# Four token buffers in the expert blocks, and one logarithm a row with a later skip term in the state-space rows

**Trace summary.** One profiled execution on the slowest core, in us unless ns is written; L12 is line 12 of the kernel. 1 busy time (PEld: TensorE's weight loads), 2 busy tenths in 40 slices (PEclk: granted clock), 3 DMA queues, 4 the chain that ended last, 5 costly groups with the idle time before them and its releaser, 6 DMA issues. The chain is left out here.

```text
span 2714.4 us, 27237 instructions
## 1 busy us (share of the span) xinstructions
PE 2162.9 (80%) x8342; PEld 1125.0 (41%) x8343; DVE 1845.7 (68%) x2475; ACT 973.8 (36%) x1787; POOL 536.0 (20%) x322
## 2 busy tenths in 40 slices
PE   0579999958999788799899997848697967588882
PEld 0245555433634354455455554713232322233331
DVE  8799999941421387688588612249989899638766
ACT  1366666641200133243244321155444443223320
POOL 0100000001126101100100003615555555400000
PEclk9989999988999899899899998969898988789896
DMA  2513223112014434423522214601100110120001
GB/s 89 188 42 125 72 85 110 32 49 87 0 67 181 155 124 168 164 93 117 189 93 93 85 66 173 178 23 32 32 30 30 31 32 31 34 95 11 21 16 31
DMA packets 115021, 221.93 MB, mean 82 GB/s; under 512 B 11760, under 2 KB 28656, under 8 KB 114928
## 3 DMA queue, kind: packets, MB, share of 16 engines
q1 hardware_dynamic: 95216, 152.58, 16.7%
q0 software_dynamic: 19712, 68.17, 7.2%
HBM read 140.89 MB, written 79.82 MB: 81 GB/s over the span
## 5 line engine op out<-in xcount | busy, mean ns | idle before, releaser
L1422 POOL TENSOR_TENSOR v_hC<-v_h,v_c 128x2048 f32<-128x2048 f32 x64 | 295.2, 4612 | 307.7 <-DVE v_h L1637 285.6
L1637 DVE TENSOR_TENSOR_SCAN v_h<-v_dA,bank 128x512 f32<-128x512 f32 x256 | 311.2, 1216 | 30.5 <-ACT v_dA L1573 16.7
L1496 PE MATMUL bank<-v_hC,ident 128*128 128x512 f32 x512 | 262.2, 661 | 4.0 <-POOL v_hC L1422 4.0
L1221 PE MATMUL bank<-wd,hT 128*128 (+1 forms) x480 | 232.9, 623 | 1.1 <-DVE hT L1295 1.1
L1200 PE MATMUL bank<-wg,xgT 128*128 x640 | 209.7, 471 | 16.2 <-DMA wd<-in_WdT 15.6
L1573 ACT ACTIVATE v_dA<-v_delta,v_A 128x512 f32<-128x512 f32 x256 | 163.1, 710 | 158.0 <-DVE v_h L1637 157.9
L1206 PE MATMUL bank<-wu,xgT 128*128 x640 | 202.6, 459 | 0.0
L1641 DVE TENSOR_TENSOR bank<-v_dut,bank 128x512 f32<-128x512 f32 x256 | 171.8, 694 | 21.9 <-PE bank L1478 13.4
L1478 PE MATMUL bank<-v_bcT,ident 128*128 128x512 f32 x128 | 82.8, 734 | 115.8 <-DVE bank L1641 115.1
L1496 PEld LDWEIGHTS bank<-v_hC,ident 128*128 128x128 f32 x512 | 110.9, 217 | 154.8 <-issue 149.5
L1200 PEld LDWEIGHTS bank<-wg,xgT 128*128 128x128 f32 x640 | 122.8, 194 | 115.1 <-issue 65.7
(11 more groups left out here) (300 smaller groups left out, 3802.1 us busy)
## 6 DMA issues: line engine op xcount, KB each, us to landing
Xe_scratch<-zeros SPq DMA_DIRECT2D x16, 1280.0 KB, 11.5
xg<-Xe_scratch SPq DMA_DIRECT2D x80, 256.0 KB, 2.8
Ye_scratch<-ys SPq DMA_DIRECT2D x80, 256.0 KB, 2.0
v_c<-C_scratch SPq DMA_DIRECT2D x64, 256.0 KB, 3.1
wg<-in_WgT POOLq DMA_DIRECT2D x16, 704.0 KB, 6.1
wu<-in_WuT POOLq DMA_DIRECT2D x16, 704.0 KB, 7.2
wkb_f<-in_f SPq DMA_DIRECT2D x32, 256.0 KB, 2.8
wd<-in_WdT POOLq DMA_DIRECT2D x16, 512.0 KB, 7.9
```

The source lines that it names most:

```text
L1221: mm = pe.matmul(ps_y[:], hT[p][0:w, j, :], wd[0:w, bass.ds(par * DW + j * C, C)], start=j == 0, stop=j == len(IJ) - 1)
L1422: pool.tensor_tensor(hC[m % 2][:], h[m % 2][:], ring[m % RING][:].rearrange("p (o t) -> p o t", o=1).to_broadcast([P, NC, T]), ALU.mult).t ...
L1496: mm = pe.matmul(ps_y[c][:], ident[:], hC[m % 2][:, c, :], start=False, stop=n == NS - 1, skip_group_check=True)
L1637: return dve.tensor_tensor_scan(h[m % 2][:, c, :], dA[m % 2][:, c, :], ps_d[c % 2][:], 0.0, ALU.mult, ALU.add)
```

**Starting point.**

| | us |
|---|---|
| median of 3 runs | 2718.12 (2712.49 to 2723.4) |
| the profiled execution | 2715.91 |
| its span in the profile | 2714.4 |
| TensorE busy | 2162.9 (80%) |
| VectorE busy | 1845.7 (68%) |
| ScalarE busy | 973.8 (36%) |
| GpSimd busy | 536.0 (20%) |

**Task.**

```python
# layer 0, feed-forward: four of 16 experts a token
def step(y, ew):
    wg, wu, wd, c = ew
    h = jax.nn.silu(xf @ wg.T) * (xf @ wu.T)
    return (y + h @ wd.T * c[:, None], None)
...
# layer 1, state space
u = conv(xp, conv_w) + conv_b                 # four taps
x_dbl = jnp.einsum('bld,ed->ble', u_bld, xproj_w)
dt, Bm, Cm = x_dbl[..., :r], x_dbl[..., r:r + n], x_dbl[..., r + n:]
delta = jax.nn.softplus(jnp.einsum('blr,dr->bld', dt, dtproj_w) + dtproj_b)
A = -jnp.exp(A_log)
deltaA = jnp.exp(delta[..., None] * A)
deltaBu = delta[..., None] * Bm[:, :, None, :] * u_bld[..., None]
def step(h, inp):
    dA, dBu, c = inp
    h = dA * h + dBu
    y = jnp.einsum('bdn,bn->bd', h, c)
    return (h, y)
...
y = jnp.transpose(ys, (1, 0, 2)) + u_bld * D_skip
```

**Change tried.** The expert blocks get four buffers for loaded tokens, not two, each with its own semaphore; four loads are issued ahead, and block n + 4 is loaded where block n + 2 was. In the state space the softplus of a row leaves exp(-|x|) of its four quarters in the `delta` tile and takes one logarithm over 128x2048, ahead of one sum over 128x2048, where each quarter had a logarithm and a sum. TensorE's next quarter waits for the relu of the last one, not for its sum. The skip term (D times u) is multiplied into the PSUM banks after the second state of a row, not ahead of the first, and the preparation of the next row starts one state later.

```diff
-        b_x, b_tx, b_xt, b_gate, b_gu, b_sl, b_h, b_st = (
-            pair(n) for n in ("b_x", "b_tx", "b_xt", "b_gate", "b_gu", "b_sl", "b_h", "b_st"))
+        b_tx, b_xt, b_gate, b_gu, b_sl, b_h, b_st = (
+            pair(n) for n in ("b_tx", "b_xt", "b_gate", "b_gu", "b_sl", "b_h", "b_st"))
+        UN = 4
+        b_x = [sem(f"b_x{q}") for q in range(UN)]
...
-            xg = [sb(f"xg{s}", [P, C], stack=st) for s in range(2)]
+            xg = [sb(f"xg{q}", [P, C], stack=st) for q in range(UN)]
...
                 @block.sync
                 def _(sp):
-                    def load(n, m, p):
-                        sp.wait_ge(b_tx[p], ZERO + m)
-                        sp.dma_start(xg[p][:], Xe[bass.ds(n * P, P)]).then_inc(b_x[p], 16)
+                    def load(n, m, q):
+                        sp.wait_ge(b_tx[q % 2], ZERO + m)
+                        sp.dma_start(xg[q][:], Xe[bass.ds(n * P, P)]).then_inc(b_x[q], 16)
 
                     def store(n, p):
                         sp.wait_ge(b_ye, ZERO + n + 1)
                         sp.dma_start(Ye[bass.ds(n * P, P)], ys[p][:]).then_inc(b_st[p], 16)
-                    load(0, 0, 0)
-                    load(1, 0, 1)
+                    for q in range(UN):
+                        load(q, 0, q)
 
                     def body(i, base):
 
                         for q in range(UN):
-                            load(i * UN + q + 2, i * (UN // 2) + q // 2 + 1, q % 2)
+                            load(i * UN + UN + q, i * (UN // 2) + q // 2 + 1, q)
                             store(i * UN + q, q % 2)
                             if q >= 2:
...
                 @block.tensor
                 def _(pe):
-                    def turn_x(n, m, p):
-                        pe.wait_ge(b_x[p], ZERO + m * 16 + 16)
+                    def turn_x(m, q, i):
+                        p = q % 2
+                        pe.wait_ge(b_x[q], ZERO + i * 16 + 16)
                         pe.wait_ge(b_xt[p], ZERO + m)
                         for c in range(NC):
-                            mm = pe.transpose(ps_x[p][:, c * P:c * P + P], xg[p][:, c * P:c * P + P], ident[:])
+                            mm = pe.transpose(ps_x[p][:, c * P:c * P + P], xg[q][:, c * P:c * P + P], ident[:])
                         mm.then_inc(b_tx[p], 1)
 
                     def gate(n, m, p, par):
@@ -1239,7 +1239,7 @@
                                 turn_h(*before[:3])
                             up(n, m, p, par)
                             if q < UN - 1 or not last:
-                                turn_x(n + 1, m + p, 1 - p)
+                                turn_x(m + p, (q + 1) % UN, i + (q + 1) // UN)
                             if q or not first:
...
-    v_w, v_soft, v_ln = (sem(n) for n in ("v_w", "v_soft", "v_ln"))
+    v_w, v_soft, v_ln, v_skip = (sem(n) for n in ("v_w", "v_soft", "v_ln", "v_skip"))
...
         du = sb("v_dut", [P, NC, T], stack=st)
         delta = [sb(f"v_delta{j}", [P, NC, T], stack=st) for j in range(2)]
-        soft = [sb(f"v_soft{j}", [P, T], stack=st) for j in range(2)]
-        relu = [sb(f"v_relu{j}", [P, T], stack=st) for j in range(2)]
+        relu = sb("v_relu", [P, NC, T], stack=st)
...
                 def delta_of(b, c):
                     if c:
-                        pe.wait_ge(v_dl, ZERO + b * NC + c)
+                        pe.wait_ge(v_soft, ZERO + (b * NC + c - 1) * 3 + 2)
                     else:
                         pe.wait_ge(v_x, ZERO + b + 1)
                     pe.matmul(ps_w[:], dw[:, c * P:c * P + P], dtT[:], start=True, stop=True).then_inc(v_w, 1)
 
                 def project_bc(b):
-                    pe.wait_ge(v_dl, ZERO + b * NC + NC)
+                    pe.wait_ge(v_soft, ZERO + (b * NC + NC - 1) * 3 + 2)
                     for c in range(NC):
                         mm = pe.matmul(ps_w[0:2 * NS, :], xw[:, c, DTR:], u[:, c, :], start=c == 0, stop=c == NC - 1)
                     mm.then_inc(v_w, 1)
...
-                            for c in range(NC):
-                                pe.matmul(ps_y[c][:], ddiag[:, c, :], u[:, c, :], start=True, stop=False,
-                                          skip_group_check=True)
                         pe.wait_ge(v_hc, ZERO + m + 1)
                         for c in range(NC):
-                            mm = pe.matmul(ps_y[c][:], ident[:], hC[m % 2][:, c, :], start=False, stop=n == NS - 1,
+                            mm = pe.matmul(ps_y[c][:], ident[:], hC[m % 2][:, c, :], start=n == 0, stop=n == NS - 1,
                                            skip_group_check=True)
                         mm.then_inc(v_y, 1)
+                        if n == 1:
+                            for c in range(NC):
+                                mm = pe.matmul(ps_y[c][:], ddiag[:, c, :], u[:, c, :], start=False, stop=False,
+                                               skip_group_check=True)
+                            mm.then_inc(v_skip, 1)
                         if b + 1 < NB:
-                            if 1 <= n < 1 + NC:
-                                convolve(b + 1, n - 1)
-                            elif n == 5:
+                            if 2 <= n < 2 + NC:
+                                convolve(b + 1, n - 2)
+                            elif n == 6:
                                 project_dt(b + 1)
-                            elif 6 <= n < 6 + NC:
-                                delta_of(b + 1, n - 6)
+                            elif 7 <= n < 7 + NC:
+                                delta_of(b + 1, n - 7)
                             elif n == 12:
                                 project_bc(b + 1)
...
@@ -1536,6 +1537,7 @@
                     act.wait_ge(v_w, ZERO + b * USES + W_CONV + c + 1)
                     if c == 0 and b:
                         act.wait_ge(v_du, ZERO + b)
+                        act.wait_ge(v_skip, ZERO + b)
...
                 def low_rank(b):
@@ -1546,14 +1548,19 @@
 
                     i = b * NC + c
                     act.wait_ge(v_w, ZERO + b * USES + W_DL + c + 1)
-                    if i >= 2:
-                        act.wait_ge(v_dl, ZERO + i - 1)
-                    act.activation(soft[c % 2][:], ps_w[:], ACT.Abs, bias=cvec[:, 1, c:c + 1]).then_inc(v_soft, 1)
-                    act.activation(relu[c % 2][:], ps_w[:], ACT.Relu, bias=cvec[:, 1, c:c + 1]).then_inc(v_soft, 1)
+                    if c == 0 and b:
+                        act.wait_ge(v_dl, ZERO + b)
+                        if b >= 2:
+                            act.wait_ge(v_du, ZERO + b - 1)
+                            act.wait_ge(v_da, ZERO + (b - 1) * NS)
+                    act.activation(delta[b % 2][:, c, :], ps_w[:], ACT.Abs, bias=cvec[:, 1, c:c + 1]).then_inc(v_soft, 1)
+                    act.activation(relu[:, c, :], ps_w[:], ACT.Relu, bias=cvec[:, 1, c:c + 1]).then_inc(v_soft, 1)
                     act.wait_ge(v_soft, ZERO + i * 3 + 2)
-                    act.activation(soft[c % 2][:], soft[c % 2][:], ACT.Exp, scale=-1.0).then_inc(v_soft, 1)
-                    act.wait_ge(v_soft, ZERO + i * 3 + 3)
-                    act.activation(ps_w[:], soft[c % 2][:], ACT.Ln, bias=1.0).then_inc(v_ln, 1)
+                    act.activation(delta[b % 2][:, c, :], delta[b % 2][:, c, :], ACT.Exp, scale=-1.0).then_inc(v_soft, 1)
+
+                def logarithm(b):
+                    act.wait_ge(v_soft, ZERO + (b + 1) * NC * 3)
+                    act.activation(delta[b % 2][:], delta[b % 2][:], ACT.Ln, bias=1.0).then_inc(v_ln, 1)
 
...
                 def row(b):
-                    act.wait_ge(v_dl, ZERO + b * NC + NC)
+                    act.wait_ge(v_dl, ZERO + b + 1)
                     for n in range(NS):
                         m = b * NS + n
                         if m >= 2:
@@ -1574,12 +1581,14 @@
                                                  scale=A[:, c, n:n + 1])
                         ins.then_inc(v_da, 1)
                         if b + 1 < NB:
-                            if 3 <= n < 3 + NC:
-                                convolved(b + 1, n - 3)
-                            elif n == 7:
+                            if 4 <= n < 4 + NC:
+                                convolved(b + 1, n - 4)
+                            elif n == 8:
                                 low_rank(b + 1)
-                            elif 8 <= n < 8 + NC:
-                                softplus(b + 1, n - 8)
+                            elif 9 <= n < 9 + NC:
+                                softplus(b + 1, n - 9)
+                            elif n == 13:
+                                logarithm(b + 1)
                             elif n == 15:
                                 input_output(b + 1)
 
...
                     softplus(0, c)
+                logarithm(0)
                 sigmoid(NB - 1)
                 act.wait_ge(v_c, ZERO + 2)
...
-                def delta_of(b, c):
```

(19 more changed lines are left out.)

**After the run.** New time over old: 0.9666, so faster.

| | before | after |
|---|---|---|
| median | 2715.3 us (2709.24 to 2723.4, 4 runs) | 2625.57 us (2617.94 to 2631.74, 4 runs) |
| span in the profile | 2714.4 us | 2630.2 us |
| TensorE busy | 2162.9 us | 2148.8 us |
| VectorE busy | 1845.7 us | 1846.4 us |
| ScalarE busy | 973.8 us | 940.4 us |

The ratio is 0.9666, 95% interval 0.9628 to 0.9704: the kernel became 3.3% faster, 90 us by the medians. The work is the same, and VectorE is as busy as before; what fell is idle time of the engines that bound two stages, some busy time of TensorE at its lower clock, and ScalarE's table loads.

What follows compares the result with a forecast made beforehand. The prediction took TensorE to bound the expert blocks and VectorE the state space. It summed 58 us (expert blocks), 12 us (ahead of row 0) and 25 us (rows) to 95 us, so 2623 us, range 2598 to 2660.

Steps and rivals of the forecast that it cites:

- Token waits and clock in the expert blocks: Expert blocks: loads two blocks earlier remove nearly all 59.7 us of token waits, and the clock rises; 58 us less expected.
- VectorE has room in the blocks: Expert blocks: VectorE, busy for 128 of 150 us in the fast stretch, has room for the faster pace.
- Preparation of row 0: State space, softplus ahead of row 0: turns shorten from 8 to about 4 us, one wide log and sum behind; 12 us less.
- Decay and spread waits in the rows: State-space rows: decay waits (16.7 us, table loads) and spread waits (most of 13.4 us, skip term) both go; 25 us less.
- The sums come out even: State-space softplus: 12 small sums against 3 wide ones cost the same, so no gain or loss.
- The way to a slower end: Small-expert blocks: token loads push weights back, VectorE's recurrence tiles bind, outweighing the state-space gain; 2735 us, slower given 0.02.

**Why the prediction was right.**

The kernel gained 90 us, and 54 of them come from the token load of the expert blocks, the main cause. That load stood in its queue behind a store that waits for the end of the next block, so it came late, at times while weights were coming in, and TensorE, the bound there, waited 59.7 us. The queue itself waited 619.5 us for the data of stores in these blocks and 1.7 us for a free token buffer. The four buffers alone, on the kernel before, took 2665.07 us against 2719.1 us (ratio 0.9805, interval 0.9788 to 0.9821) and left 3.9 us of TensorE's wait. Two buffers with each load put ahead of one more store took 2665.65 us (0.9803, 0.9786 to 0.9819). So lead in the queue is what counts, and the buffers are one way to it. The rest came from the state space. One logarithm a row alone took 2690.11 us (0.9901). The later skip term with the later preparation alone took 2706.68 us (0.9951).

Point by point, against a forecast of 2623 us in 2598 to 2660 us, measured 2625.57 us:

- **Token waits and clock in the expert blocks, forecast 58 us, measured 50.4.** The mechanism was right and the size 8 us too high. The wait for tokens gave 55.8 us, but weight waits rose from 15.6 to 28.6 us and waits for VectorE's copy of the transposed product from 1.1 to 9.1 us. The clock gave less than forecast. At the rate of the fast stretch ahead of the change (0.284 us for a matmul, not 0.303) some 22 us of busy time would have gone; TensorE's busy time from the first token transpose to the last fell by 15.5 us, from 667.3 to 651.8. The forecast did say that weight waits may grow where experts are small. They grew with two buffers too (33.6 us), which speaks against the deeper token queue as their cause. That TensorE gets to the next expert sooner fits both runs; more room for weights was not tried, so this cause is not shown.
- **VectorE has room in the blocks.** Nearly: its busy time in the 150 us from 1205 us rose from 108 to 121 us, and TensorE now waits for it 17 times, 1.4 us at the longest.
- **Preparation of row 0, forecast 12 us, measured 16.6.** The forecast had the turns of the four quarters fall from 8 to about 4 us, with one wide logarithm and sum behind them. From the first absolute value to the end of the sum the time fell from 29.9 to 17.4 us, which is the 12 forecast: the three turns fell to 3.3 us each, 14 us less together, and the time from the start of the last quarter's absolute value to the end was 7.5 us, not 5.8. Another 4 us were left out of the forecast: the projection to B and C waits for the last relu now, not for the last sum, and runs beside the logarithm. It ended after the sum before, and ScalarE waited 4.11 us for it.
- **Decay and spread waits in the rows, forecast 25 us, measured 26.4.** In the kernel before VectorE waited 16.7 us for decays (the exponentials of ScalarE) and 13.4 us for the spread (TensorE's copy of a row of B to all partitions), and 0 and 0.5 us after. One logarithm a row alone left 2.9 us of decay waits and 11.0 us of spread waits and took 13.8 us off the rows. The later skip term with the later preparation alone left 12.9 us of decay waits and 1.2 us of spread waits and took 15.6 us off. Those two add to 29.4 us, 3 more than both together give, since some waits go with either edit. The forecast laid all 12 decay waits to the table loads; nine of them (13.8 us) were theirs, and three of 0.96 us came where ScalarE had waited for TensorE's first convolution of the next row. It laid most of the spread waits to the skip term, and 9.1 us of the 13.4 stand right behind it in the trace.
- **The sums come out even.** Nearly: 12 of 0.67 us (8.0 us) became 3 of 2.27 us (6.8 us).
- **The way to a slower end**, token loads that push the weights back until VectorE's tiles bind, did not come: the expert stretch is 50 us shorter in spite of 13 us more for weights.

So the total came closer than its terms: 8 us too much in the expert blocks stand against 5 us too little ahead of row 0 and 1 us too little in the rows, and the forecast sum of 95 us against 93.4 us in the changed stretches. In the profiled executions 9.2 us were lost elsewhere, in code that did not change. Some 6 us of them are that the profiled execution of the changed kernel was slower than the median of its runs. The ratios of the three parts alone multiply to 0.9805 x 0.9901 x 0.9951 = 0.966, and all together gave 0.9666 (0.9628 to 0.9704). An interplay of the parts beyond that interval, some 10 us, is not there; the 3 us in the rows lie within it.

Why one logarithm did so much is seen on ScalarE. A quarter of the softplus in a row of the kernel before (start, duration):

```profile
2016.54 0.63 ACT L1554 ACTIVATE v_soft<-v_soft 128x512 f32<-128x512 f32 x1
2017.19 1.28 ACT L1556 ACT_TABLE_LOAD   x1
2018.49 0.60 ACT L1556 ACTIVATE bank<-v_soft 128x512 f32<-128x512 f32 x1
2019.10 1.28 ACT L1573 ACT_TABLE_LOAD   x1
2020.40 2.56 ACT L1573 ACTIVATE v_dA<-v_delta,v_A 128x512 f32<-128x512 f32 x4
```

A logarithm of 0.60 us costs two loads of ScalarE's function tables, 1.28 us each (`ACT_TABLE_LOAD`), and the four decays end at 2022.96. VectorE's scan begins there:

```profile
2020.20 1.29 DVE L1641 TENSOR_TENSOR bank<-v_dut,bank 128x512 f32<-128x512 f32 x2
2022.99 1.22 DVE L1637 TENSOR_TENSOR_SCAN v_h<-v_dA,bank 128x512 f32<-128x512 f32 x1 [1.50 <-ACT v_dA L1573]
```

The scan had waited 1.50 us. In the changed kernel the pair of loads comes once in a row, where ScalarE is ahead:

```profile
2110.72 1.28 ACT L1563 ACT_TABLE_LOAD   x1
2112.02 1.91 ACT L1563 ACTIVATE v_delta<-v_delta 128x2048 f32<-128x2048 f32 x1
2113.95 1.28 ACT L1580 ACT_TABLE_LOAD   x1
```

In the state space of the kernel before there were 16 loads ahead of logarithms and 13 ahead of decays; in the changed kernel there are 4 and 4. The Trainium skill (ScalarE: Activation LUTs, "Table sets: the hidden batching unit") says that cheap functions such as relu and abs are in every set, and advises to do all of one set before switching. The trace agrees: in the rows the absolute value and the relu have no load ahead of them, the logarithm and the exponential after it have.

**What to carry to other kernels.**

A load that stands behind a store in one queue inherits that store's wait, with a free buffer too (the queue waited 619.5 us for stores' data and 1.7 us for a buffer here): look in the queue's own timeline at when the load was issued against when its data were needed, and move it ahead of the store or deepen the buffers. Where a cheap instruction drags a pair of table loads into each step of a loop, gather its quarters into one wide instruction; the gain is what the bounding engine waited for it (13.8 us in the rows here), with the lockstep ahead of the loop on top. When a wait goes, expect the next one in line to grow: of the 56 us won, 13 us came back as weight waits and 8 us as waits for VectorE.

**What the runs showed of the hardware.**

The granted clock of TensorE fell after a token wait in the kernel before. After the 6.08 us stand that ended at 1124.39 us, the clock over the next 3.3 us was 0.50, which is 1.2 GHz, and then it rose again. Each row is a stretch and its length, then busy time and instructions of PE, PEld, DVE, ACT and POOL, the clock, the DMA share and GB/s:

```profile
1124.20:1127.50 3.30, 3.11 (x7) 1.91 (x8) 0.00 (x0) 1.93 (x3) 0.00 (x0) 0.50 0.01 4
1127.50:1132.00 4.50, 4.50 (x11) 2.15 (x10) 3.28 (x4) 2.58 (x4) 0.87 (x2) 0.72 0.01 2
1132.00:1140.00 8.00, 3.44 (x14) 1.98 (x12) 6.79 (x9) 0.86 (x2) 1.89 (x3) 1.00 0.94 331
```

Six matmuls of the down projection took 5.08 us there, and 2.74 us at 1097.86 us, where TensorE had not stood. So the waits cost more than their own length. With them gone the mean of one such matmul fell from 623 to 596 ns, and TensorE's busy time in the stretch of the blocks by 15.5 us, while the net gain there stayed at 50.4 us, since other waits grew. The Trainium skill (TensorE: Matmul & The Clock Gate, "What's actually happening") says that the throttled clock is the default and activity releases it; the rows agree, 0.50 after the stand and 1.00 some 8 us later.
